# Cross-attention with the exponentials of blocks 2 to 5 a group ahead, under a running maximum

**Profile.** How to read it: one execution, slowest core, us unless ns; L and a number is a source line. 1 busy time by engine, 2 the same in 40 slices (tenths; PEclk the granted TensorE clock), 3 DMA queues, 4 the chain that set the end, 5 groups by cost and what they waited for, 6 DMA issues and landing times. The chain is left out here.

```text
span 1994.7 us, 31120 instructions
## 1 busy us (share of the span) xinstructions
PE 1827.2 (92%) x9374; PEld 1496.1 (75%) x9374; DVE 1102.6 (55%) x2337; ACT 1086.1 (54%) x2217; POOL 577.4 (29%) x553
## 2 busy tenths in 40 slices
PE   9999898899898889998998998998988999999998
PEld 6787676677676678876776776776765688999997
DVE  3666676676676666676766766766656641000002
ACT  3204786786776873047768768768737442122111
POOL 0301433433433423014334334334463120000001
PEclk9999999899999999999999999999999999999999
DMA  8651644644634635616446346346310817477552
GB/s 248 213 190 53 131 103 95 131 93 107 131 87 106 131 112 194 204 48 133 95 103 135 86 106 139 84 108 128 97 50 2 315 52 263 185 262 263 213 185 66
DMA packets 415378, 271.52 MB, mean 136 GB/s; under 512 B 304837, under 2 KB 354117, under 8 KB 411200
## 3 DMA queue, kind: packets, MB, share of 16 engines
q1 hardware_dynamic: 411136, 262.02, 48.2%
q10 hardware_dynamic: 2880, 4.55, 0.7%
q0 software_dynamic: 1280, 3.93, 0.6%
HBM read 151.50 MB, written 45.81 MB: 99 GB/s over the span
## 5 line engine op out<-in xcount | busy, mean ns | idle before, releaser
L1246 PE MATMUL crs_ov<-crs_pt,crs_vh 128*128 128x512 f32 x1024 | 426.9, 419 | 125.1 <-POOL crs_pt L705 107.6
L695 POOL TENSOR_TENSOR crs_vl<-crs_vraw,crs_vh 128x512 fp32r<-128x512 f32 x128 | 166.5, 1301 | 821.2 <-ACT crs_vh L822 821.2
L1246 PEld LDWEIGHTS crs_ov<-crs_pt,crs_vh 128*128 128x128 f32 x1024 | 198.6, 194 | 206.6 <-issue 108.3
L1221 PE MATMUL crs_ring<-crs_kh,crs_ql 128*128 128x512 f32 x512 | 214.1, 418 | 0.3 <-DVE crs_kl L995 0.3
L1001 DVE CUSTOM_DVE_ANT_0 crs_more<-crs_ring,crs_maskb 128x512 f32<-128x512 f32 x256 | 173.1, 684 | 67.0 <-PE crs_ring L1221 67.0
L985 DVE SCALAR_TENSOR_TENSOR crs_pt<-crs_tp,crs_pt 128x512 fp32r<-128x512 f32 x232 | 159.3, 688 | 87.3 <-ACT crs_pt L798 87.1
L1246 PE MATMUL crs_ov<-crs_pt,crs_vl 128*128 128x512 f32 x512 | 204.8, 400 | 0.0
L1221 PE MATMUL crs_ring<-crs_kh,crs_qh 128*128 128x512 f32 x512 | 204.5, 399 | 0.0
L1221 PE MATMUL crs_ring<-crs_kl,crs_qh 128*128 128x512 f32 x512 | 204.4, 399 | 0.0
L787 ACT ACTIVATE crs_prob<-crs_prob,crs_nmax 128x512 f32<-128x512 f32 (+1 forms) x192 | 165.1, 863 | 62.9 <-DVE crs_nmax L1006 62.9
L995 DVE TENSOR_TENSOR crs_kl<-crs_ring,crs_kh 128x512 fp32r<-128x512 f32 x128 | 88.4, 691 | 176.8 <-ACT crs_kh L826 176.8
(11 more groups left out here) (298 smaller groups left out, 3829.9 us busy)
## 6 DMA issues: line engine op xcount, KB each, us to landing
moe_w<-in_L_ffn_w SPq DMA_DIRECT2D x48, 1024.0 KB, 12.7
v_scratch<-crs_more SPq DMA_DIRECT2D x64, 512.0 KB, 2.9
crs_vraw<-v_scratch SPq DMA_DIRECT2D x128, 256.0 KB, 2.9
ex_w<-in_L_ffn_w SPq DMA_DIRECT2D x16, 1024.0 KB, 13.5
crs_prob<-in_ctx SPq DMA_DIRECT2D x16, 512.0 KB, 4.5
crs_wo<-in_L_xattn_Wo SPq DMA_DIRECT2D x16, 512.0 KB, 4.1
moe_w<-in_L_ffn_sw SPq DMA_DIRECT2D x8, 1024.0 KB, 12.9
qry_wq<-in_L_xattn_Wq SPq DMA_DIRECT2D x16, 256.0 KB, 4.1
```

The source lines that it names most:

```text
L695: nc.gpsimd.tensor_tensor(vl[:, n % VR, :, :], vraw[:, n % 2, :, :], vh[:, n % VR, :, :].bitcast(F32), ALU.subtract).then_inc(s["v_lo"], 1)
L1221: m = pe.matmul(ring[at % RING][:, :], a[:, t // RT, rows], w[:, n % KR, :], start=i == 0, stop=i == 2)
L1246: m = pe.matmul(ov[:, :], a[:, k // NC % VR, k % NC, :], w[:, k % PT, :], start=k == 0 and i == 0, stop=k == SCH - 1 and i == 2)
```

**Timings so far.**

- time, median of 3 runs: 1998.19 us (1994.07 to 1999.36)
- profiled execution: time, span: 1996.58 us, 1994.7 us
- busy: TensorE, VectorE, ScalarE, GpSimd: 1827.2, 1102.6, 1086.1, 577.4 us
- one group, start to start: 76.0 us
- matmuls of a group at full clock: spacing in the timeline: 0.227 us (474.42, 474.65, 474.87 us)
- the same after a wait of over 2 us: 0.43 us (464.52 to 466.81 us)
- turning by TensorE, two 128x128 in the timeline: 0.22 us (415.19, 415.41 us)
- transposing DMA, median to landing: 4.3 us

**Reference program.**

```python
k = jnp.repeat(k, GRP, axis=1); v = jnp.repeat(v, GRP, axis=1)
scores = jnp.einsum('bhtd,bhsd->bhts', q, k) / np.sqrt(128)
scores = jnp.where(mask, scores, -jnp.inf)
attn = nan_to_num(softmax(scores, axis=-1), 0.0)
out = jnp.einsum('bhts,bhsd->bhtd', attn, v)
x = x + out.reshape(B, T, H * 128) @ Wo
```

**Change tried.** The exponentials of blocks 2 and 3 (item 2) and of blocks 4 and 5 (item 4) of the next group run inside the current group, under the maximum of the blocks known by then (after block 3, and after block 5). A factor, exp(final maximum's shift) times 2^15, then takes the place of the fixed scale 2^15 in both halves and in the sum of the row. Blocks 0 and 1, and 6 and 7, keep the final maximum and the factor 2^15. All exponentials now take two blocks at once. Block 2 goes over from TensorE to the transposing DMA, so three items of two blocks are turned by DMA, in place of one of one block and two of two. ScalarE casts the odd chunks from 8 on back, GpSimd the even ones. The row sum's inverse moves to the middle of the group.

```diff
-    PIECES = {0: 1, 1: 1, 2: 1, 3: 1, 4: 2, 6: 2}
+    PIECES = {0: 2, 2: 2, 4: 2, 6: 2}
-    DMA_FROM = 3
-    ITEMS = (3, 4, 6)
+    DMA_FROM = 2
+    ITEMS = (2, 4, 6)
     PLANES = 3
-    GROUP_EXP = {0: ((1, 2),), 1: ((1, 3),), 2: ((2, 0), (2, 1)), 3: ((2, 2),), 4: ((2, 3), (3, 0)), 5: ((3, 1),), 6: ((3, 2),), 7: ((3, 3),),
-                 9: ((4, 0),), 10: ((4, 1),), 11: ((4, 2),), 12: ((4, 3),), 14: ((6, 0),), 16: ((6, 1),), 17: ((6, 2),), 18: ((6, 3),)}
-    HIGH_AT = {5: (3, 0), 6: (3, 1), 7: (3, 2), 8: (3, 3), 10: (4, 0), 11: (4, 1), 12: (4, 2), 13: (4, 3),
-               15: (6, 0), 16: (6, 1), 18: (6, 2), 19: (6, 3)}
-    LOW_AT = {6: (3, 0), 7: (3, 1), 8: (3, 2), 9: (3, 3), 11: (4, 0), 12: (4, 1), 13: (4, 2), 14: (4, 3),
-              16: (6, 0), 17: (6, 1), 19: (6, 2), 20: (6, 3)}
+    LAST_MAX = {0: SB - 1, 2: 3, 4: 5, 6: SB - 1}
+    EXP_AT = {8: (6, 0), 10: (6, 1), 12: (6, 2), 13: (6, 3)}
+    NEXT_EXP_AT = {20: (2, 0), 21: (2, 1), 22: (2, 2), 23: (2, 3), 28: (4, 0), 29: (4, 1), 30: (4, 2), 31: (4, 3)}
+    HIGH_AT = {0: (2, 0), 1: (2, 1), 2: (2, 2), 3: (2, 3), 5: (4, 0), 6: (4, 1), 7: (4, 2), 8: (4, 3),
+               14: (6, 0), 15: (6, 1), 16: (6, 2), 17: (6, 3)}
+    LOW_AT = {1: (2, 0), 2: (2, 1), 3: (2, 2), 4: (2, 3), 6: (4, 0), 7: (4, 1), 8: (4, 2), 9: (4, 3),
+              15: (6, 0), 16: (6, 1), 17: (6, 2), 18: (6, 3)}
+    ON_SCALAR = [k for k in range(TK, SCH) if k % 2]
+    ON_VECTOR = []
+    ON_POOL = [k for k in range(TK, SCH) if k not in ON_SCALAR and k not in ON_VECTOR]
...
+            def factors(u):
+                act.wait_ge(s["max_ready"], u * MAXES + MAXES)
+                act.activation(factor[:, :, 1:3], shift[:, :, :], ACT.Exp, bias=unit_log[:, 0:1]).then_inc(s["p_ready"], 1)
...
             def plane_high(b, u, n, t):
                 i = half_of(n, t)
-                act.wait_ge(s["p_ready"], u * (QT * NP) + PIECE_OF[n] * QT + t + 1)
+                act.wait_ge(s["p_ready"], u * EXPS + FACTOR + (t + 1 if n == 6 else 0))
                 if not (isinstance(u, int) and u == 0 and i < PLANES):
                     act.wait_ge(t_ld[i % PLANES], planes_used(b, u, i))
-                act.activation(plane(i, n, 0), probs_of(n, t), ACT.Copy, scale=UNIT).then_inc(s["a_done"], 1)
+                act.activation(plane(i, n, 0), probs_of(n, t), ACT.Copy, scale=factor[:, t, PIECE_OF[n]:PIECE_OF[n] + 1]).then_inc(s["a_done"], 1)
...
                         if pv:
                             k = n * NC + q
                             if k < TK:
                                 pt_high(b, u, k)
-                            if k in HIGH_FIRST:
-                                plane_high(b, u, *HIGH_AT[k])
-                            for item in GROUP_EXP.get(k, ()):
-                                exp_piece(u, *item)
-                            if k in HIGH_AT and k not in HIGH_FIRST:
-                                plane_high(b, u, *HIGH_AT[k])
-                            if k >= TK and cast_on_scalar(k):
+                            if k in EXP_AT:
+                                exp_piece(u, *EXP_AT[k])
+                            if k in HIGH_AT:
+                                plane_high(b, u, *HIGH_AT[k])
+                            if k in NEXT_EXP_AT and not last:
+                                n_, t_at = NEXT_EXP_AT[k]
+                                exp_piece(u + 1, n_, t_at, MAX_COL[n_])
+                            if k in ON_SCALAR:
                                 pt_cast(b, u, k)
...
-            def turn(b, u, k):
+            def turn(b, u, k, whole=False):
                 if k % NC == 0 and k // NC in PIECES:
-                    pe.wait_ge(s["p_ready"], u * (QT * NP) + (PIECE_OF[k // NC] + 1) * QT)
+                    pe.wait_ge(s["p_ready"], u * EXPS + (PIECE_OF[k // NC] + 1) * QT if whole else exps_done(u, 0, QT - 1))
...
+                    if pv and n == 4:
+                        inverse(u)
+                    if n - (1 if pv else 0) in (3, 5):
+                        maxima(R, u + 1, n - (1 if pv else 0), op)
```

More of the change, by code:

```diff
@@ L350, in cross @@
     VST = 2
-    PIECES = {0: 1, 1: 1, 2: 1, 3: 1, 4: 2, 6: 2}
[L354 to L358, removed]
-    DMA_FROM = 3
-    ITEMS = (3, 4, 6)
+    PIECES = {0: 2, 2: 2, 4: 2, 6: 2}
+    BESIDE = {t: (2, t) for t in range(GRP * RT)}
+    BESIDE.update({7 + 2 * t: (4, t) for t in range(GRP * RT)})
@@ L363, in cross @@
+    BESIDE.update({15 + 2 * t: (6, t) for t in range(GRP * RT)})
+    DMA_FROM = 2
+    ITEMS = (2, 4, 6)
     TK = DMA_FROM * NC
-    DK = SCH - TK
     PLANES = 3
     UNIT = 2.0 ** 15
+    UNIT_LOG = 15 * 0.6931471805599453
     HALVES = QT * len(ITEMS)
     USES = [len(range(i, HALVES, PLANES)) for i in range(PLANES)]
-    GROUP_EXP = {0: ((1, 2),), 1: ((1, 3),), 2: ((2, 0), (2, 1)), 3: ((2, 2),), 4: ((2, 3), (3, 0)), 5: ((3, 1),), 6: ((3, 2),), 7: ((3, 3),),
-                 9: ((4, 0),), 10: ((4, 1),), 11: ((4, 2),), 12: ((4, 3),), 14: ((6, 0),), 16: ((6, 1),), 17: ((6, 2),), 18: ((6, 3),)}
@@ L373, in cross @@
-    HIGH_AT = {5: (3, 0), 6: (3, 1), 7: (3, 2), 8: (3, 3), 10: (4, 0), 11: (4, 1), 12: (4, 2), 13: (4, 3),
-               15: (6, 0), 16: (6, 1), 18: (6, 2), 19: (6, 3)}
-    HIGH_FIRST = (5, 6, 7, 10, 11, 18)
-    LOW_AT = {6: (3, 0), 7: (3, 1), 8: (3, 2), 9: (3, 3), 11: (4, 0), 12: (4, 1), 13: (4, 2), 14: (4, 3),
-              16: (6, 0), 17: (6, 1), 19: (6, 2), 20: (6, 3)}
+    LAST_MAX = {0: SB - 1, 2: 3, 4: 5, 6: SB - 1}
+    MAX_COL = {0: 0, 2: 1, 4: 2, 6: 0}
+    MAX_COUNT = (3, 1, 2)
@@ new lines, in cross @@
+    MAXES = 4
+    EARLY = (2, 4)
+    EXP_AT = {8: (6, 0), 10: (6, 1), 12: (6, 2), 13: (6, 3)}
[4 more added lines that the diff above has]
+              15: (6, 0), 16: (6, 1), 17: (6, 2), 18: (6, 3)}
@@ L379, in cross @@
+    ON_SCALAR = [k for k in range(TK, SCH) if k % 2]
+    ON_VECTOR = []
+    ON_POOL = [k for k in range(TK, SCH) if k not in ON_SCALAR and k not in ON_VECTOR]
     PIECE_OF = [i for i, k in enumerate(PIECES.values()) for _ in range(k)]
     NP = len(PIECES)
+    EXPS = QT * NP + 1
+    FACTOR = QT * (NP - 1) + 1
     MASKS = 4
@@ L435, in cross @@
         mx = t_.sb("mx", [P, QT, SB])
-        nmax = t_.sb("nmax", [P, QT])
+        nmax = t_.sb("nmax", [P, QT, 3])
+        shift, factor = t_.sb("shift", [P, QT, 2]), t_.sb("factor", [P, QT, NP])
+        unit_log = t_.sb("unit_log", [P, 1])
         rs = t_.sb("rs", [P, QT, NP])
@@ L517, in halves, with parts, done_by, exps_done @@
             return (u - b) * HALVES
+        def parts(b, u, mine):
+            return (u - b) * (TK + 2 * len(mine)) + b * SCH
+        def done_by(mine, k):
+            return 2 * len([i for i in mine if i <= k])
         def casts(b, u):
-            return (u - b) * DK
-        def cast_on_scalar(k):
-            return k % 2 == 1
+            return (u - b) * (2 * len(ON_POOL))
+        def exps_done(u, n, t):
+            at = {2: 0, 4: QT, 0: 2 * QT, 6: FACTOR}[n]
+            return u * EXPS + at + t + 1
         def planes_used(b, u, i):
@@ L664, in group @@
                         query_load(b, g + 1)
[L665 to L673, removed]
+                    turn_by_dma(b, u, 2)
+                    values_load(b, g - 1, 3, u)
+                    values_load(b, g - 1, 4, u)
+                    turn_by_dma(b, u, 4)
+                    values_load(b, g - 1, 5, u)
+                    values_load(b, g - 1, 6, u)
+                    turn_by_dma(b, u, 6)
+                    values_load(b, g - 1, 7, u)
+                    values_load(b, g, 0, u + 1)
                 group(1, u0, True, False)
@@ L739, in group @@
                         for q in range(NC):
-                            if not cast_on_scalar(n * NC + q):
+                            if n * NC + q in ON_POOL:
                                 pt_cast(b, u, n * NC + q)
@@ L780, in _, with exp_piece @@
         def _(act):
-            def exp_piece(u, n, t):
-                act.wait_ge(s["max_ready"], u + 1)
+            def exp_piece(u, n, t, col=0):
+                act.wait_ge(s["max_ready"], u * MAXES + MAX_COUNT[col])
                 if not (isinstance(u, int) and u == 0):
-                    act.wait_ge(s["inv_chain"], u * 3)
+                    act.wait_ge(s["inv_chain"], u * 4)
                 w = probs(t, n * BANK, (n + PIECES[n]) * BANK)
-                act.activation(w, w, ACT.Exp, bias=nmax[:, t:t + 1], accum_out=rs[:, t, PIECE_OF[n]:PIECE_OF[n] + 1]).then_inc(s["p_ready"], 1)
+                act.activation(w, w, ACT.Exp, bias=nmax[:, t, col:col + 1], accum_out=rs[:, t, PIECE_OF[n]:PIECE_OF[n] + 1]).then_inc(s["p_ready"], 1)
+            def factors(u):
+                act.wait_ge(s["max_ready"], u * MAXES + MAXES)
+                act.activation(factor[:, :, 1:3], shift[:, :, :], ACT.Exp, bias=unit_log[:, 0:1]).then_inc(s["p_ready"], 1)
             def exp_ahead(u, n, q):
@@ L870, in first_part @@
                             exp_piece(u, 0, t)
```

(85 more changed lines are left out.)

**After the run.** The edit cost 3.3% of the run time.

The changed kernel took 2061.03 us (median of 4 runs, 2058.86 to 2067.8) against 1996.13 us before in the same comparison: a ratio of 1.033 with a 95% interval of 1.0299 to 1.0362. It is slower by 65 us. The profiled execution took 2067.8 us, with a span of 2066.1 us.

The account below looks back on a forecast made before the run. TensorE, by its work plus waits and low clock, was taken to bound cross-attention; 76 - 1.75 - 13 + 1 + 7.5 gave about 70 us a group, 14 groups saving about 80 us: 1920 us, range 1875 to 1980.

Parts of the forecast that it names:

- The sum: Per-group forecast: 76 - 1.75 - 13 + 1 + 7.5, so about 70 us; 14 groups save about 80 us.
- its two large terms: In a group's sum: minus 13 us for TensorE's waits and low clock, plus 7.5 us for a stall at the start.
- TensorE's three waits for GpSimd's cast: Value products at three block ranges' first chunks: waits of 2.86, 2.09 and 2.42 us, about 7.4 us, should mostly go.
- 6 us of low clock: Matmuls 0.43 us apart instead of 0.23 after each of the three waits, about 2 to 3 us lost each time.
- one wait for a plane: Group's start: block 2's fourth half waits for the first DMA, ScalarE with it; stall with low clock 7 to 8 us.
- wider exponentials: Group's start: turning waits for four exponentials of 1.14 us instead of four of 0.72, about 1 us.
- 1.75 us of transposes: Cross-attention group: the change takes 16 transposes, 1.75 us, from TensorE.
- The way to a slower time: ScalarE's plane wait recurs at halves three to seven, 3 us each at low clock; group 79 us; slower's chance 0.10.

**Why the prediction was wrong.**

The main cause of the loss: at the front of each group, up to the value product of chunk 11, ScalarE stands in order behind the transposing DMA's round trip. Eight high halves go through three buffers (planes) there, the first transpose starts late, and the queue mixes transposes with value loads, which ScalarE also needs. In one group four of the eight halves waited for a plane, 11.6 us in all; over the kernel ScalarE waited 197.1 us for planes in place of 46.4, and the front of a group grew from 27.8 to 40.2 us. With five buffers, block 2's low halves one chunk earlier (and the next query's load behind its transposes) and block 3's values loaded ahead of those transposes, the same change took 1928.1 us, where the change as made took 2061.0 and the kernel before 1996 to 1999. Together they are worth 133 us, 9.5 us of a group's 79.6. Room for the five buffers was made by leaving out the mask of all but 512 context rows; with three buffers the moves of order alone gave 1991.9 us.

The prediction was 1920 us, a gain of about 6 us in each of 14 groups; measured was a loss of 4.4. The sum missed by some 10 us a group, about half of it in each of its two large terms.

- **TensorE's three waits for GpSimd's cast would go, 13 us a group with the low clock behind them.** The direction was right, the size too large, and the reason given held for one wait of three. From chunk 11 on a group takes 39.4 us in place of 47.4, so 8.0 came, and about as much (39.0 to 40.7 us left) in every variant that was run. The term counted 6 us of low clock, 2 to 3 behind each wait. Of the kernel before, the stretches behind the three waits show it behind two only (columns: stretch, us, then PE, PEld, DVE, ACT, POOL busy, granted clock, share of DMA, GB/s):

```profile
444.12:446.98 2.86, 2.86 (x6) 1.82 (x6) 2.86 (x6) 2.15 (x4) 1.98 (x2) 0.50 0.88 163
...
454.84:457.50 2.66, 2.66 (x12) 2.22 (x13) 2.39 (x6) 2.66 (x4) 1.98 (x2) 1.00 1.06 192
...
464.52:467.30 2.78, 2.78 (x7) 2.20 (x8) 0.62 (x3) 1.10 (x2) 0.99 (x2) 0.50 0.86 159
```

  After the waits of 2.86 and 2.42 us six matmuls stand 0.43 us apart at a granted clock of 0.50 (the lower level, 1.2 GHz), about 1.4 us lost each; after the wait of 2.09 us they stand 0.23 us apart at 1.00. So the waits had about 10.3 us to give (7.4 and 2.9), not 13, and not all of it came: in a group of the changed kernel 0.29 and 1.39 us remain, and in each of three groups of the fastest variant three waits of 0.5 to 2.2 us. The prediction had GpSimd wait for the transposing DMA at the start of each block range. Only the middle wait was that. Ahead of the first and the third GpSimd stood at the low half of a value block, for which ScalarE, busy with exponentials and planes, had been late with the high half; the third, at chunk 20, lies in the middle of a two-block range whose transposes had all landed by 453.04. GpSimd's timeline of the kernel before has it:

```profile
440.60 1.28 POOL L695 TENSOR_TENSOR crs_vl<-crs_vraw,crs_vh 128x512 fp32r<-128x512 f32 x1 [8.18 <-ACT crs_vh L822]
...
453.04 1.12 POOL L705 CAST crs_pt<-crs_prob 128x512 fp32r<-128x512 f16 x1 [0.92 <-DMA crs_more<-crs_planes]
...
460.99 1.29 POOL L695 TENSOR_TENSOR crs_vl<-crs_vraw,crs_vh 128x512 fp32r<-128x512 f32 x1 [4.17 <-ACT crs_vh L822]
```

- **The start of the group would lose 7 to 8 us at one wait for a plane, and 1 us for wider exponentials.** This is the step that failed and that turned a gain into a loss: with 8.5 us lost there and only 8.0 won behind it, a group would still have gained about 1 us. Up to chunk 11 a group lost 12.4 us net, although 1.75 us of transposes were gone, so about 14. The prediction priced one wait, for the fourth half's plane. In the trace that wait was 4.6 us, and the sixth, seventh and eighth half waited again, 0.7, 3.0 and 3.4 us, since a plane that comes back late is sent off late. Each wait also holds up the copies out of PSUM and the casts that stand behind it in ScalarE's order, and TensorE then ran at a granted clock of 0.52 from 458 to 468 us.
- **What the sum did not have: the DMA queue's order.** Block 3's values were queued behind block 2's four transposes, and block 4's transposes behind two value loads, the second waiting for the first. Loading block 3's values first took 33 us off alone, and 47 us off with five buffers, where ScalarE had waited 83.6 us for value loads.
- **What the sum put at nothing: the late first transpose.** It counted a plane's round trip as high half, low half and landing (1.05, 1.32 and 4.3 us by its rows, 6.7 together) with no time between them. In the trace the first plane takes 10.8 us, from 432.97 to 443.78: the high half is done at 434.1, and VectorE starts the low half at 437.92, behind the query's and a key block's low parts. All that follows starts that much later. With the low halves one chunk earlier (and the query's load moved out of their way) the kernel took 2006.8 us: 54 us less, 3.9 in each of 14 groups.
- **The way to a slower time** that the prediction named, the wait for planes recurring at each half, a group of 79 us and a kernel of about 2040, is what happened in kind (79.6 us). It got 0.10 of the chances. ScalarE's timeline of the kernel before already had a wait of 1.75 us for a plane, with twelve halves spread over chunks 5 to 19; eight wide halves within chunks 0 to 8 should have made it the likeliest case:

```profile
444.83 1.06 ACT L815 ACTIVATE crs_planes<-crs_more 128x1024 f16<-128x1024 f32 x1 [1.75 <-DMA crs_prob<-crs_planes]
```

- **That the transposing DMA is simply too slow for the bytes** is ruled out. Twelve two-block transposes a group, as in the change, fit into a 70.2 us group with GpSimd waiting 12.2 us for them in the whole kernel.
- **That the best variant's 1928 us lies near the forecast** is in part chance: its front takes 29.4 us, 1.6 more than before, where the forecast had 6.75 more (8.5 less 1.75 of transposes), and the rest takes 40.7 us, 6.7 less than before, where the forecast had 13 less.

The Trainium skill says in "Perfetto Trace Analysis" (Optimization Strategy) that the same gap repeating for a stretch on the engine that should be saturated can mean too little memory for the next tile, and names the buffer count. The trace agrees in part, on ScalarE, which held TensorE up: five buffers cut ScalarE's wait for them from 197.1 to 6.8 us, but the time by 51 us only, because a value load behind the transposes in the queue took over as the wait (83.6 us).

**What to carry to other kernels.**

A stage that is moved to start earlier starts where its buffers, its helpers' order and its queue were laid out for other work: follow one buffer through its round trip (here high half, low half, issue, landing), and multiply by the number of uses over the number of buffers. An estimate from the numbers above: 10.8 us x 8 / 3 is 29 us, more than the 27.8 us that the whole front had taken before. An engine that works in order passes on every such wait to all that stands behind it, so price the wait at every reuse, not at the first. When buffers are added and the gain stays short, look which wait took their place; here it was a load behind the transposes in the same queue, and reordering a few lines was worth more than two buffers (69 us against 51, and 133 together).

**What the runs showed of the hardware that was not expected.**

Transposes that follow each other reach a steady rate, which the prediction did not price. The windows view of the changed kernel, in two stretches full of them, the second with a value load at its end (columns as above):

```profile
441.00:448.00 7.00, 5.65 (x26) 4.45 (x25) 3.81 (x6) 4.17 (x6) 2.39 (x3) 0.80 1.14 209
...
460.00:467.00 7.00, 6.26 (x16) 4.39 (x15) 2.51 (x6) 5.40 (x10) 2.16 (x3) 0.50 1.13 214
```

The core's DMA engines are full there (a share of 1.13 to 1.14) at 209 to 214 GB/s, and a two-block transpose lands 4.6 us after its issue (median), and 4.7 us in the kernel with five planes and both orders. The Trainium skill's "DMA: Bandwidth & Descriptors" (Latency and other measured facts) gives 261 GB/s for a DMA transpose with a non-contiguous middle dimension and 350 to 400 for a contiguous one. These stretches stay below both, and for this case the measurement decides.

The second stretch also shows TensorE at a granted clock of 0.50, the lower of its two levels (1.2 GHz), after TensorE had waited 3.20 us up to 458.45 us; its 6.26 us of busy time there hold 16 matmuls.
